# Pair-summed tap products in the last strip's halves, with later small loads and a two-step aggregate

**Profile.** How to read it: one execution, slowest core, us unless ns; L and a number is a source line. 1 busy time by engine, 2 the same in 40 slices (tenths; PEclk the granted TensorE clock), 3 DMA queues, 4 the chain that set the end, 5 groups by cost and what they waited for, 6 DMA issues and landing times.

```text
span 946.8 us, 10242 instructions; the slowest of 8 cores (939.5 to 946.8 us)
## 1 busy us (share of the span) xinstructions
PE 614.4 (65%) x3796; PEld 568.4 (60%) x3796; DVE 795.9 (84%) x846; ACT 420.8 (44%) x723; POOL 68.2 (7%) x83
## 2 busy tenths in 40 slices
PE   0000000000010499899999999999999999998996
PEld 0000000000010499899998999999999999998555
DVE  4887897888877617787899999999999999997887
ACT  0000000000010135656777778778678679675343
POOL 0000000000000000001022011110110110210001
PEclk9999999999999999999999999999999999999898
DMA  8999999999999322137499599797798897786367
GB/s 252 343 341 345 341 344 340 340 343 340 337 342 315 123 68 68 51 69 111 111 164 190 121 217 220 200 190 206 174 268 204 203 207 204 184 189 192 89 178 208
DMA packets 61493, 206.68 MB, mean 218 GB/s; under 512 B 27828, under 2 KB 29956, under 8 KB 41732
## 3 DMA queue, kind: packets, MB, share of 16 engines
q1 hardware_dynamic: 43348, 157.46, 49.5%
q0 software_dynamic: 18096, 48.57, 28.8%
HBM read 155.68 MB, written 25.17 MB: 191 GB/s over the span
## 4 chain that ended last, share of the span: by engine, by line
PE 46%; DMA 29%; DVE 17%; issue 5%; ACT 2%; SPq 1%; POOL 0%; DVEq 0%; ACTq 0%
DMA t_buf<-in_x_all 26%; PE ps L618 8%; DVE acc L1124 7%; PE ps L681 7%; PE ps L646 6%; PE ps L647 6%; PE ps L648 6%; DVE y L1050 5%; DMA acc<-tmp 3%; PE ps L713 2%; PE ps L631 2%; PE ps L714 2%; PE ps L717 2%; PE ps L715 2%; PE ps L716 2%
## 5 line engine op out<-in xcount | busy, mean ns | idle before, releaser
L1124 DVE SCALAR_TENSOR_TENSOR acc<-t_buf,taps,acc 128x2048 f32<-128x2048 f32 (+4 forms) x224 | 387.6, 1737 | 3.6
L618 PE MATMUL ps<-dft_s,xt 128*128 128x128 f32 x870 | 124.9, 281 | 248.4 <-DMA xt<-in_x_px 247.7
L1050 DVE BATCH_NORM_STATS2 y<-t_buf 128x6 f32<-128x512 f32 x384 | 236.9, 680 | 57.6 <-DMA t_buf<-in_x_all 57.1
L618 PEld LDWEIGHTS ps<-dft_s,xt 128*128 128x128 f32 x870 | 118.8, 196 | 254.7 <-DMA xt<-in_x_px 248.8
L774 ACT ACTIVATE bx_hi<-ps 128x384 fp32r<-128x384 f32 x145 | 71.9, 496 | 274.0 <-PE ps L618 270.3
L646 PE MATMUL ps<-wi_hi,bx_hi 128*128 128x384 f32 x435 | 160.0, 368 | 3.0 <-DVE tf L1103 1.6
L648 PE MATMUL ps<-wi_hi,bx_lo 128*128 128x384 f32 x435 | 147.9, 340 | 0.0
L647 PE MATMUL ps<-wi_lo,bx_hi 128*128 128x384 f32 x435 | 147.7, 340 | 0.0
L1103 DVE TENSOR_TENSOR tf<-ps,fil 128x384 f32<-128x384 f32 x145 | 80.0, 553 | 49.9 <-PE ps L648 48.2
L681 PE MATMUL ps<-dftt_s,tf 128*128 128x128 f32 (+1 forms) x816 | 106.4, 274 | 3.8 <-DVE tf L1103 3.8
L681 PEld LDWEIGHTS ps<-dftt_s,tf 128*128 128x128 f32 x816 | 103.1, 191 | 6.5 <-DVE tf L1103 6.4
(11 more groups left out here) (73 smaller groups left out, 592.5 us busy)
## 6 DMA issues: line engine op xcount, KB each, us to landing
t_buf<-in_x_all SPq DMA_DIRECT2D x94, 1024.0 KB, 15.9
xt<-in_x_px SPq DMA_DIRECT2D x72, 384.0 KB, 5.2
y<-in_x_own POOLq DMA_DIRECT2D x18, 1024.0 KB, 13.1
out<-y SPq DMA_DIRECT2D x18, 1024.0 KB, 7.5
tmp<-tmp POOLq DMA_DIRECT2D x12, 1024.0 KB, 9.1
acc<-tmp POOLq DMA_DIRECT2D x12, 1024.0 KB, 8.9
t_buf<-in_x_all SPq DMA_DIRECT2D x8, 256.0 KB, 16.1
y<-in_x_own POOLq DMA_DIRECT2D x3, 600.0 KB, 13.6
```

The source lines that it names most:

```text
L618: mm = nc.tensor.matmul(dft_bank(n)[:, k * P:(k + 1) * P], xt[:, u % XRING, q, k * P:(k + 1) * P], dft_s[:], start=(k == 0), stop=(k == KT ...
L1050: ins = nc.vector.bn_stats(bnst[:, at:at + 6], ring[:, n % RING, i * BN:(i + 1) * BN])
L1124: nc.vector.scalar_tensor_tensor(dst, src, weight, dst, ALU.mult, ALU.add).then_inc(tap[k], 1)
```

**Timings so far.**

- time, median of 3 runs: 948.31 us (948.15 to 949.29)
- profiled execution: 948.57 us, span of its slowest core 946.8 us
- busy: VectorE, TensorE, ScalarE, GpSimd: 795.9, 614.4, 420.8, 68.2 us
- rate of the DMA in the first slice of 23.7 us, then in the stage of statistics: 252, then about 343 GB/s
- chain that ended last: TensorE, DMA, VectorE: 46%, 29%, 17% of the span
- statistics `bn_stats` x384: 236.9 us busy, 680 ns each
- taps `scalar_tensor_tensor` x224: 387.6 us busy, 1737 ns each

**Computes.**

```python
# x: (2, 384, 256, 256); w_in (384, 384); w_dw (384, 1, 3, 3); w_out (384, 192)
def gn(v, G=32, eps=1e-5):            # group norm without scale
    g = v.reshape(B, G, C // G, H, W)
    return ((g - mean(g)) / sqrt(var(g) + eps)).reshape(v.shape)

t = einsum('bchw,oc->bohw', gn(x), w_in)
tf = rfft2(t in 8x8 patches) * fft_filter
t = irfft2(tf)
t = conv3x3_depthwise(t, w_dw)        # padding SAME
x1, x2 = t[:, :192], t[:, 192:]
g = gelu(x1) * x2                     # exact gelu
out = x + einsum('bchw,oc->bohw', g, w_out)
```

**Patch.** Windows 8 and 9 get tap products made by ScalarE and summed by DMA: four in window 8 (tiles 2 and 0), two in window 9 (tile 2). Their VectorE taps fall by as many. The tap sums of window 8 on TensorE come after part 0 of stage 8 instead of part 1, and the first four outward products of window 7 move from slots 3, 4, 8, 8 to slot 8, behind them. The lists of ScalarE, GpSimd and VectorE in stages 8 to 11 are rewritten; window 9's output rows go to the other half of `t_buf` instead of `tmp`. The eleven small inputs are issued from SyncE one behind each of the chunks 6 to 16, and what VectorE does with them moves from the start to chunk 24. The third tile's aggregate is made over 29 chunks first, whose result is written back as one entry and aggregated with the last three chunks. One small scalar step (`v[11]`) moves ahead of the split of `w_in`.

```diff
@@ -68,6 +68,12 @@
 LO = HID2 - P
 
 
+SMALL_FROM = RING
+SPLITS_AT = 24
+
+MERGED = NCHUNK - 3
+
+
 
 
 def has_more(g):
@@ -99,12 +105,12 @@
 NW = len(WINDOWS)
 
 TENSOR_WINDOWS = (NW - 3, NW - 2)
-SUMMED_AFTER = {(NW - 3, 1): NW - 3, (NW - 3, PARTS - 1): NW - 2}
-
-PRODUCT_LATER = {0: 1, **{w: 0 for w in range(1, NW - 3)}, NW - 3: 5}
+SUMMED_AFTER = {(NW - 3, 0): NW - 3, (NW - 3, PARTS - 1): NW - 2}
+
+PRODUCT_LATER = {0: 1, **{w: 0 for w in range(1, NW - 3)}}
 
 OUT_SLOTS = {1: (5, 6, 7, 8, 9, 10, 11, 12, 12, 13, 13, 14),
-             NW - 3: (3, 4, 8, 8, 13, 13, 13, 13, 18, 18, 18, 18),
+             NW - 3: (8, 8, 8, 8, 13, 13, 13, 13, 18, 18, 18, 18),
              NW - 2: (8, 13, 13, 18, 18, 18), NW - 1: (8, 13, 13, 18, 18, 18), NW: (13, 18, 18)}
 OUT_SLOTS.update({S: (3, 5, 6, 7, 8, 10, 11, 12, 13, 15, 15, 16) for S in range(2, NW - 3)})
 
@@ -221,7 +227,7 @@
 
 
 DMA_TAPS = {2: ((0, 1), (0, -1)), 0: ((0, 1), (0, -1))}
-DMA_WINDOWS = range(2, NW - 3)
+DMA_WINDOWS = {2: range(2, NW - 1), 0: range(2, NW - 2)}
 SUM_IN = {2: 0, 0: 1}
 TMPS = 2
 
@@ -230,24 +236,25 @@
 
 def dma_taps(tile, w):
 
-    return DMA_TAPS.get(tile, ()) if w in DMA_WINDOWS else ()
-
-
-def dma_before(w):
-
-    return sum(v < w for v in DMA_WINDOWS)
+    return DMA_TAPS[tile] if tile in DMA_TAPS and w in DMA_WINDOWS[tile] else ()
+
+
+def dma_before(tile, w):
+
+    return sum(v < w for v in DMA_WINDOWS[tile])
 
 
 def products_made(w, tile, i):
 
 
-    return 4 * dma_before(w) + list(DMA_TAPS).index(tile) * 2 + i + 1
+    first = 2 * sum(dma_before(k, w) for k in DMA_TAPS)
+    return first + (2 if tile == 0 else 0) + i + 1
 
 
 def vector_first(w):
 
 
-    return 2 if 2 <= w < NW - 3 else 0
+    return 2 if 2 <= w < NW - 1 else 0
 
 
 def vector_taps(tile, w):
@@ -323,6 +330,7 @@
         piece_in = [[sem(f"piece_in{n}_{i}") for i in range(CHUNK // BN)] for n in range(KT * NCHUNK - IN_PIECES)]
         chunk_used = sem("chunk_used")
         stat_ready = sem("stat_ready")
+        merged = sem("merged")
         gs = sem("gs")
         gp = sem("gp")
         ga = sem("ga")
@@ -418,7 +426,7 @@
             rows, cols = area(w)
             if w == NW - 2:
 
-                return tmp[:, m // 2, SR // 2 * (m % 2):SR // 2 * (m % 2 + 1)]
+                return t_buf[:, (win_strip(w) + 1) % 2, m, 4:4 + SR // 2, 1:1 + SIDE]
             return y[:, m, rows, cols]
 
         def own(x, w, m):
@@ -445,15 +453,14 @@
 
         @block.sync
         def _(sp):
...
+            small = ((wi[:], w_in.rearrange("(k p) o -> p k o", p=P)),
...
+                     (taps[:], w_dw.rearrange("(k p) o -> p k o", p=P)))
 
             def load(u):
 
@@ -481,7 +488,12 @@
 
             def load_late_x():
 
-                sp.wait_ge(gelu_ready, (NW - 3) * 2)
+                sp.wait_ge(g_ready, (NW - 3) * 2)
+                sp.wait_ge(tmp_ready, products_made(NW - 4, 0, 1))
+                for k in range(KT):
+                    sp.wait_ge(tap[k], taps_before(k, NW - 3))
+                    if k != vector_first(NW - 4):
+                        sp.wait_ge(center_ready[k], centers_before(k, NW - 3))
                 sp.wait_ge(b_done, PAIRS)
                 for w in (NW - 2, NW - 1):
                     for m in range(KT):
@@ -497,6 +509,9 @@
                 if n < IN_PIECES:
                     sp.dma_start(ring[:, n % RING],
                                  x_all[n // NCHUNK, n % NCHUNK]).then_inc(chunk_in[n % RING], 16)
+                    if SMALL_FROM <= n < SMALL_FROM + len(small):
+                        dst, src = small[n - SMALL_FROM]
+                        sp.dma_start(dst, src).then_inc(set_in, 16)
                     continue
 
                 for i in range(CHUNK // BN):
@@ -570,16 +585,29 @@
                     return
 
                 pool.wait_ge(tap[k], taps_before(k, w + 1))
-                pool.wait_ge(pair_in[k], dma_before(w + 1) * 16)
+                pool.wait_ge(pair_in[k], dma_before(k, w + 1) * 16)
                 fence()
                 pool.dma_start(acc[:, k, *area(w)], tmp_of(w, k, 0), accum_op=ALU.add).then_inc(tap_in[k], 16)
 
             for S in range(NW + 1):
-                add_pair(S, 2)
-                add_taps(S, 2)
+                if S == NW - 3:
+                    add_pair(S, 2)
+                    add_taps(S, 2)
+                    add_pair(S, 0)
+                    add_taps(S, 0)
+                    add_pair(S + 1, 2)
+                    add_x(S - 1, 0)
+                    add_x(S - 1, 1)
+                    add_taps(S + 1, 2)
+                    add_x(S - 1, 2)
+                    continue
+                if S < NW - 3:
+                    add_pair(S, 2)
+                    add_taps(S, 2)
                 add_x(S - 1, 0)
-                add_pair(S, 0)
-                add_taps(S, 0)
+                if S < NW - 3:
+                    add_pair(S, 0)
+                    add_taps(S, 0)
                 add_x(S - 1, 1)
                 add_x(S - 1, 2)
 
@@ -880,14 +908,15 @@
                 if not dma_taps(k, w):
                     return
                 if h == 0:
+                    there = there_before(w)
                     if (k, i) == (2, 0):
                         act.wait_ge(emptied, t_there(w))
                         wait(act, halo_ready, win_strip(w) * KT)
-                        wait(act, pair_in[0], dma_before(w) * 16)
+                        wait(act, pair_in[0], dma_before(0, there) * 16)
                     elif k == 2:
-                        wait(act, tap_in[0], dma_before(w) * 16)
+                        wait(act, tap_in[0], dma_before(0, there) * 16)
                     else:
-                        act.wait_ge((pair_in if i == 0 else tap_in)[2], dma_before(w + 1) * 16)
+                        act.wait_ge((pair_in if i == 0 else tap_in)[2], dma_before(2, w + 1) * 16)
                 _, src, weight = dw_ops(w, k)[1][i]
                 rows = half_rows(w, h)
                 ins = nc.scalar.activation(tmp_of(w, k, i)[:, rows], src[:, rows], ACT.Copy, scale=weight)
@@ -900,7 +929,7 @@
                 if h == 0:
                     if dma_taps(k, w):
 
-                        act.wait_ge(tap_in[k], dma_before(w + 1) * 16)
+                        act.wait_ge(tap_in[k], dma_before(k, w + 1) * 16)
                     else:
                         act.wait_ge(tap[k], taps_before(k, w + 1))
                 src = (acc[:, 0] if k == 0 else acc[0:LO, 2])[:, *area(w)]
@@ -968,20 +997,22 @@
                     between = ((l1, [], [], [], []),) + (PARTS - 1) * (MOST * ([],),)
                 elif w == NW - 3:
 
+                    c0_next = halves(center, NW - 2, 0)
+                    m_next = [halves(product, NW - 2, 2, i) for i in range(2)]
                     between = (
-                        (c2, l1, [], [], [make_diag]),
-                        ([], [], h0 + h1 + h2, [], c1[:1] + g0 + g2nd + c1[1:]),
-                        MOST * ([],),
+                        (m[0], l1, [make_diag], m[1], c0),
+                        (m[2] + c1[:1] + m[3] + m_next[0] + m_next[1] + c0_next + c1[1:], [], h0 + h1 + h2, g2nd, []),
+                        ([], [], [], [], g0),
                         ([], [], [], [], l2),
                     )
                 elif w == NW - 2:
 
                     c1_last, c2_last = halves(center, NW - 1, 1), halves(center, NW - 1, 2)
                     between = (
-                        (c2, l1, c2_last, c1_last, []),
-                        (g0, c1[:1] + g2nd + c1[1:], [], [], []),
-                        (l2, [], [], [], []),
-                        (halves(leading_part, w, 1), [], [], [], []),
+                        (l1, [], c1[:1], g2nd, c2_last + c1_last + g0 + c1[1:]),
+                        (l2, [], [], [], halves(leading_part, w, 1)),
+                        MOST * ([],),
+                        MOST * ([],),
                     )
                 elif w == NW - 1:
 
@@ -1022,22 +1053,27 @@
         @block.vector
         def _(dve):
 
...
+            aggregated = bnst[:, (MERGED * (CHUNK // BN) - 1) * 6:]
 
             for n in range(KT * NCHUNK):
                 k, c = n // NCHUNK, n % NCHUNK
+                if n == SPLITS_AT:
+                    split_weights()
                 if c == 0 and k:
 
                     dve.wait_ge(stat_ready, k)
@@ -1050,9 +1086,21 @@
                     ins = nc.vector.bn_stats(bnst[:, at:at + 6],
                                              ring[:, n % RING, i * BN:(i + 1) * BN])
                 ins.then_inc(chunk_used, 1)
+                if k == KT - 1 and c == MERGED - 1:
+
+                    dve.wait_ge(chunk_used, n + 1)
+                    nc.vector.bn_aggr(mv[:, k], bnst[:, 0:MERGED * (CHUNK // BN) * 6]).then_inc(merged, 1)
+                    dve.wait_ge(merged, 1)
+                    for half in range(2):
+                        nc.vector.memset(aggregated[:, 3 * half:3 * half + 1], MERGED * CHUNK / 2).then_inc(merged, 1)
```

(87 more changed lines are left out.)

**Predicted.** Loads were taken to pace the statistics stage, TensorE and ScalarE to limit VectorE's saving in the last strip. 948.3 less 3 (loads), 0.7 (aggregate) and 1 (tail) gave about 943.6 us, range 938 to 950.

**Effect.** Run time stayed within half a per cent, up by 0.32%.

| | before | after |
|---|---|---|
| median of 12 runs each | 948.23 us | 951.32 us |
| ratio | 1 | 1.0032, 95% interval 1.0022 to 1.0042 |
| profiled execution, its slowest core's span | 948.57, 946.8 us | 951.03, 949.1 us |
| spans of the eight cores | 939.5 to 946.8 us | 946.1 to 949.1 us |
| last addition of VectorE, the compute's end (slowest core) | 944.4 us | 940.5 us |

Two of the twelve runs of after (1027.71 and 1024.66 us) had a lower clock on one die and are not in the ratio; the median of the other ten is 951.12 us. The change costs 0.3%, although the last compute of the slowest core ends 4 us sooner (2 us by the medians over the eight cores, 940.8 and 938.9).

A forecast was written before the change was run, and what follows sets the result against it.

The forecast's parts named there:

- the early part: Statistics stage at the start: image chunks sent before small loads, 3 us off, and most of the aggregate made earlier, 0.7 off.
- the two-step aggregate: End of the statistics: most of the aggregate moves ahead of the last three chunks, ending at 317.0 instead of 317.7, 0.7 us off.
- the last strip's sum: Tail from the transfer chain's end near 891 to 943, plus 2 or 3 for other waits, against 946.8: 1 us off.
- sets of products of 7 each: Last strip, after the second nine-tap sums of 16.1 us: two sets of products follow, 7 us each.
- last row and store: Very end of the core, behind the two sets of products: some 6 us.
- The held sum bank: Last strip: ScalarE empties the second sum bank only behind the transfer chain and product copies, chain ending near 891 us.
- The chain of four transfers: ScalarE's list in the last strip: pair and sum for tile 2, then tile 0, ending near 891 us.
- VectorE's 7.9 us: Last strip: VectorE loses six tap steps of 1.31 us, paying only as far as TensorE and ScalarE let it.
- loading chunks first: Statistics stage: image chunks issued ahead of the eleven small loads, recovering the slow start only partly, 3 us off.
- the six small steps: A term of the third tile's aggregate estimate, beside 3.3 us for 29 chunks: an estimated 1.3 us.
- The half transfers: Last strip's DMA transfers of half size: estimated at 5 us each, against 9 us for a full one.
- The way to the other side: Last strip: 6.5 us half transfers hold a sum bank to about 897, TensorE stalls, 951 us; slower had chance 0.13.

**Why the prediction was wrong.**

943.6 us (938 to 950) was forecast, faster; 951.3 was measured, slower by 0.32%. The main cause of the slowdown is the headline part itself: four tap products of window 8 and two of window 9, made by ScalarE and summed by DMA. With these products alone taken out of the changed kernel its ratio to the kernel before fell from 1.0032 to 0.9974, by 5.5 us, although VectorE then does 7.9 us more work; 0.9974 is also the ratio with only the early part of the change (the late small loads and the two-step aggregate) on the kernel before. A second cause lies in the rewritten list of ScalarE: with the high part of window 9 moved behind window 8's outward banks, and the products in place, the ratio fell from 1.0032 to 0.9989, by 4.1 us. With both taken out, and window 9's rows stored without gaps, the kernel took 941.01 us, 0.9902.

The step that failed is the last strip's sum. It was forecast to bring 1 us and cost 5.5, which is 6.5 of the 7.7 us by which the forecast was off; the other 1.2 lie in the early part. Within that sum the steps behind the nine-tap sums failed: window 8's outward products, taken at 7 us without a gap, took 13.3, and the end behind window 9's last addition, taken at 6 us, took 9.9. The terms stand here against the slowest core of the changed kernel:

| | forecast | measured |
|---|---|---|
| start of window 9's nine-tap sums | 907.0 us | 902.8 |
| those sums | 16.1 | 15.6 |
| from their end to window 8's last outward bank emptied ("sets of products of 7 each") | 7 | 13.3 |
| from there to window 9's last addition (the second set) | 7 | 7.6 |
| from there to the end of the core ("last row and store") | 6 | 9.9 |
| end | 943.1, with 2 or 3 more for other waits | 949.1 |

- The held sum bank (the second of the two that take window 8's nine-tap sums on TensorE) was seen, and priced too high. The chain of four transfers was forecast to end near 891 with the bank behind it. The fourth was issued at 885.53 us, which with the 4.7 us of such a transfer gives an estimate of 890, but the bank waits only for the first two and was emptied at 883.3 (5.1 us of ScalarE's time spent at the wait for the transfer into the accumulator). So the second sums began 4.2 us sooner than forecast. The hold is still the place where the products cost: TensorE stood 3.54 us and then ran at a granted clock of 0.50, and without the products the second sums began 3.6 us sooner on cores whose clock still fell, and 6.7 on those where it stayed. Against the slowest core of the kernel before, which lost time there too (its second sums began 50.3 us after window 7's product of halves, in the changed kernel 49.3), this stretch is no loss; the loss lies in the steps behind it.
- The second stall was missed altogether. Behind the first of window 8's outward banks ScalarE's list now has the high part of window 9, which waits 3.87 us for VectorE's product; the banks stay full, TensorE stands 3.32 us and its clock falls again on five of eight cores. The prediction counted "two sets of products of 7 each" without a gap. With the high part moved behind the banks that stretch, counted from the start of the sums, fell from 28.2 to 24.4 us (medians over the cores).
- The end was taken from compute: last row and store, some 6 us. Compute did end sooner, at 940.5 instead of 944.4 us on the slowest cores, and saved nothing, since the core now ended 8.6 us behind its last addition instead of 2.4. In both kernels the core ends some 18 us after window 8's last bank is emptied (17.9 before, 18.0 after), which is the x load, the store, and the two stores queued behind it. In the kernel before the last row's addition came nearly level with these stores; in the changed one no store waits for VectorE.
- That VectorE's 7.9 us would pay only as far as TensorE and ScalarE let it: right. They shortened the run by nothing. The greater part turned into one idle wait, 8.04 us where it was 2.79, for a high part that ScalarE's list holds back until the old window's twelve outward banks are emptied.
- The early part was forecast at 3 us for loading chunks first and 0.7 for the two-step aggregate. Alone on the kernel before it brought 0.26% (0.09 to 0.43), 2.5 us. Direction right, 1.2 us too much. The aggregate ended at 316.3 us where it had ended at 317.7, 1.4 sooner and not 3.7 (317.0 was worked out for the second step alone); which of the two steps brought the 1.4 was not separated. Of the terms for the second step, the six small steps took 0.3 us where 1.3 was estimated.
- The half transfers were taken at 5 us; by their medians they took 6.5 for a pair and 4.7 for a sum.
- The way to the other side was priced at 951 us, with each transfer at 6.5 us and a sum bank held to 897. The measured 951.3 meets that number by luck: the bank was released at 883.3, and the time was lost in the second stall and behind it.

Not settled: what the gaps between window 9's rows cost in time. Closing them moved the ratio from 1.0032 to 1.0021 in the changed kernel and from 0.9989 to 0.9987 with the order mended, both within the intervals. Nor is it settled why the products cost 8.1 us with the order and the rows mended and 5.5 without; that the second stall then hides part of what an earlier start of the sums gives is an argument. Whether it is ScalarE's wait for the transfers alone that costs, or also its time for the copies and the traffic itself, no run separates. The kernel with both causes taken out was run four times.

**What to carry to other kernels.**

Before work is moved off the busiest engine, follow its waits on the engine that takes it over: an in-order list that waits for a transfer with a full PSUM bank behind it stops TensorE, and the clock makes that wait cost more than its length. Find what the last store hangs on, counted back from the end of the core, and judge a change by the time of that one event as well as by the end of compute: here all eight kernels ended 16.5 to 18.5 us after window 8's last bank was empty, by medians over the cores, while their last addition lay anywhere from 3.6 to 9.6 us before the end. That is a regularity of eight traces, not a test. When a change reorders lists, recompute every "this ends about when that ends", since the reordering moves both.

**What the runs showed of the hardware.**

The same wait of 3.32 us in the middle of nearly full stretches brought the granted clock to 0.50 on some cores of one execution and left it at 1.00 on others; where it fell, the outward products took 0.43 us each instead of 0.23, and the stretch was 2.0 us longer. After the first nine-tap sums of the kernel without the products it fell on four of eight cores with no wait of TensorE at all, and three of them began the second sums 3.0 us later for it. In the last microseconds of a core, where window 9's stores were under way, the DMA engines moved 286 GB/s at a share of 0.97 when the rows lay apart in packets of 512 bytes, and 384 GB/s at 1.03 when they lay one behind the other, 4 KB in each partition.
